# Splitting the square weight matrices by half slabs in sixteen steps in place of whole slabs in eight

**Profiler page.** How to read it: one execution, slowest core, us unless ns; L and a number is a source line. 1 busy time by engine, 2 the same in 40 slices (tenths; PEclk the granted TensorE clock), 3 DMA queues, 4 the chain that set the end, 5 groups by cost and what they waited for, 6 DMA issues and landing times.

```text
span 815.8 us, 15086 instructions
## 1 busy us (share of the span) xinstructions
PE 798.4 (98%) x5710; PEld 475.5 (58%) x5710; DVE 677.4 (83%) x1076; ACT 497.8 (61%) x740; POOL 83.7 (10%) x120
## 2 busy tenths in 40 slices
PE   8999999999999999999999999999999999999997
PEld 7444444444444444444444444456777676878976
DVE  5988888888888888788788878579898998978984
ACT  4856665566655665665665566251566775876863
POOL 0321222222211233300000000000000000000000
PEclk9999999999999999999999999999999999999999
DMA  9998988888898888888888884240639787885810
GB/s 370 270 312 287 269 299 268 275 272 246 242 253 278 276 263 248 242 248 267 271 270 265 239 236 147 61 203 1 273 141 388 283 324 297 300 319 185 336 54 27
DMA packets 124133, 199.98 MB, mean 245 GB/s; under 512 B 106802, under 2 KB 107314, under 8 KB 109108
## 3 DMA queue, kind: packets, MB, share of 16 engines
q1 hardware_dynamic: 123652, 198.54, 74.8%
q10 hardware_dynamic: 432, 0.79, 0.3%
HBM read 173.09 MB, written 0.52 MB: 213 GB/s over the span
## 4 chain that ended last, share of the span: by engine, by line
PE 71%; DVE 16%; issue 5%; ACT 5%; DMA 2%; DVEq 0%; ACTq 0%; SPq 0%
PE ps L1264 21%; PE ps L1236 21%; PE ps L1426 14%; PE ps L1470 5%; DVE cTl L788 4%; DVE cNl L793 2%; DVE cm L799 2%; ACT prob L540 2%; PE ps L1453 2%; DMA land<-wmats_dram 2%; DVE wl L914 1%; DVE acc L824 1%; ACT ph L537 1%; DVE pl L810 1%; PE ps L1193 1%
## 5 line engine op out<-in xcount | busy, mean ns | idle before, releaser
L1264 PE MATMUL ps<-cNh,pTh 128*128 128x512 f16 x392 | 148.6, 379 | 0.9 <-DMA pTl<-pl 0.9
L1264 PE MATMUL ps<-cNl,pTh 128*128 128x512 f16 x392 | 148.6, 379 | 0.0
L1264 PE MATMUL ps<-cNh,pTl 128*128 128x512 f16 x392 | 148.6, 379 | 0.0
L534 ACT ACTIVATE alpha<-dm 128x1 f32<-128x1 f32 x56 | 11.4, 203 | 190.3 <-DVE dm L805 190.3
L793 DVE TENSOR_TENSOR cNl<-rawN,cNh 128x1024 f16<-128x1024 f32 x112 | 122.9, 1098 | 0.0
L788 DVE TENSOR_TENSOR cTl<-rawT,cTh 128x896 f16<-128x896 f32 x112 | 120.5, 1116 | 0.1
L810 DVE TENSOR_TENSOR pl<-prob,ph 128x896 f16<-128x896 f32 x56 | 61.3, 1094 | 71.2 <-ACT prob L540 71.2
L914 DVE SCALAR_TENSOR_TENSOR wl<-wraw,wh 128x2048 f16<-128x2048 f32 (+1 forms) x53 | 118.5, 2242 | 0.1
L624 ACT ACTIVATE wh<-wraw 128x2048 f16<-128x2048 f32 x52 | 98.8, 1905 | 11.3 <-PE ps L1264 9.9
L525 ACT ACTIVATE cNh<-rawN 128x1024 f16<-128x1024 f32 x112 | 99.7, 941 | 0.4 <-PE ps L1264 0.4
L521 ACT ACTIVATE cTh<-rawT 128x896 f16<-128x896 f32 x112 | 99.7, 944 | 0.0
(11 more groups left out here) (248 smaller groups left out, 1272.1 us busy)
## 6 DMA issues: line engine op xcount, KB each, us to landing
wraw<-wexp_dram SPq DMA_DIRECT2D x60, 1024.0 KB, 6.4
rawT<-ctx_t_dram SPq DMA_DIRECT2D x28, 1792.0 KB, 7.5
rawN<-ctx_nat_dram SPq DMA_DIRECT2D x28, 1792.0 KB, 11.9
land<-wmats_dram SPq DMA_DIRECT2D x8, 512.0 KB, 12.6
wts<-wmats_dram SPq DMA_DIRECT2D x1, 1024.0 KB, 8.3
pTh<-ph SPq DMA_TRANSPOSE x56, 3.1
pTl<-pl SPq DMA_TRANSPOSE x56, 2.7
wts<-wmats_dram ACTq DMA_DIRECT2D x1, 512.0 KB, 7.2
```

The lines of the kernel that those rows point to most:

```text
L1264: last = mm(psO[:, b, :], p[:, t, b * P:(b + 1) * P], k[:, par, t], start=(t == 0 and p is pTh and k is cNh), stop=(t == KT - 1 and p is pTl))
```

**Old kernel.**

| | us |
|---|---|
| time, median of 3 runs | 819.27 (818.41 to 819.95) |
| the profiled execution | 817.94 |
| its span in the profile | 815.8 |
| TensorE (PE) busy | 798.4 (98%) |
| VectorE (DVE) busy | 677.4 (83%) |
| ScalarE (ACT) busy | 497.8 (61%) |
| GpSimd (POOL) busy | 83.7 (10%) |

**Computes.**

```python
x = x + xattn(ctx, ctx, layernorm(x), Wk, Wv, bv, Wq, bq, Wo, bo)   # softmax(q k^T / sqrt(512)) v, then Wo
x = x + attn(layernorm(x), W1, W2, bias, table)                     # y @ W1 + conv(y, table) @ W2 + bias
x = x + ffn(layernorm(x), router_w, expert_bias, w1, w3, w2, sw1, sw3, sw2)
```

**Modification.** The constant `FIRST` goes from 9 to 17. A slab is loaded in every odd step from 1 to 15 (before: in each of the steps 1 to 8), and each of the steps 1 to 16 splits half of one, 128 x 512. The load of a slab waits until both halves of the one before are split. The load of x1 moves from step 9 to step 17, and steps 9 to 16 are written out too for ScalarE and VectorE.

```diff
-FIRST = 9
+FIRST = 17
...
             def load_square(k):
-                need(sp, s_sql, k)
+                need(sp, s_sql, 2 * k)
                 c = 2 * (k % 2)
                 sp.dma_start(land[:], wmats[2 + k // 2][:, c:c + 2]).then_inc(s_land, 16)
...
                 if n == FIRST:
                     sp.dma_start(x1[:], tok_view(x)).then_inc(s_again, 16)
-                window(n, n % 2, more_t=(n < NG - 2), more_n=(n < NG - 1), square=n - 1 if n < FIRST else None)
+                window(n, n % 2, more_t=(n < NG - 2), more_n=(n < NG - 1), square=n // 2 if n < FIRST and n % 2 == 1 else None)
...
             def square_hi(k):
-                if k < 4:
+                if k < 2 * DC:
                     act.wait_ge(s_pe, 6)
-                act.wait_ge(s_land, 16 * k + 16)
-                c = 2 * (k % 2)
-                nc.scalar.activation(square(k // 2)[0][:, c:c + 2], land[:], ACT.Copy, scale=WSC).then_inc(s_sqh, 1)
+                act.wait_ge(s_land, 16 * (k // 2) + 16)
+                c = k % DC
+                nc.scalar.activation(square(k // DC)[0][:, c], land[:, c % 2], ACT.Copy, scale=WSC).then_inc(s_sqh, 1)
...
             def square_lo(k):
                 dve.wait_ge(s_sqh, k + 1)
-                c = 2 * (k % 2)
-                hi, lo = square(k // 2)
-                V.scalar_tensor_tensor(lo[:, c:c + 2].rearrange("p c n -> p (c n)"), land[:].rearrange("p c n -> p (c n)"),
-                                       WSC, hi[:, c:c + 2].rearrange("p c n -> p (c n)"), ALU.mult, ALU.subtract)\
-                    .then_inc(s_sql, 1)
+                c = k % DC
+                hi, lo = square(k // DC)
+                V.scalar_tensor_tensor(lo[:, c], land[:, c % 2], WSC, hi[:, c], ALU.mult, ALU.subtract).then_inc(s_sql, 1)
...
-            pe.wait_ge(s_sql, 8)
+            pe.wait_ge(s_sql, 4 * DC)
```

**Effect.** Run time stayed within half a per cent, down by 0.37%.

The changed kernel takes 816.18 us (median of 7 runs, 814.84 to 817.11), against 819.27 us before (818.41 to 820.49); the ratio is 0.9963 with a 95% interval of 0.9953 to 0.9973. The forecast was 816.2 us. The profiled execution took 816.47 us.

The account below looks back on a forecast made before the run. VectorE's chain was taken to bound whole-slab split steps, TensorE the others. Removing 5.0 us, less 1.4 us and up to 1.7 us allowed, gave 1.9 to 3.6 us; taking 3.1 us predicted 816.2 us, range 814.6 to 818.2 us.

Parts of the forecast that it names:

- VectorE's chain and not TensorE bounds a step with a whole-slab split, by 0.62 us: Attention loop, steps with a whole-slab split: VectorE's chain takes 18.76 us against TensorE's 18.14 us, an excess of 0.62 us.
- this cost 8 x 0.62 = 5.0 us: Attention loop before the change: eight steps with a whole-slab split each lose 0.62 us, 5.0 us that the change removes.
- sixteen half splits lose 1.4 us: First sixteen loop steps after the change: VectorE's chain at 18.23 us exceeds TensorE's by 0.09 us, costing 1.4 us.
- 1.7 us more allowed for late handoffs: Same sixteen steps: an estimated 0.1 us per step, because the two engines' limits lie so close that late handoffs show.
- The sum: Net gain over the loop: 1.9 us at the careful end, 3.6 us at the plain sum, 3.1 us taken.
- The way to the other side: Sixteen loop steps: each half split still costs 0.62 us, 9.9 us instead of 5.0, giving 824.2 us; slower overall had chance 0.06.
- the loads' pace: Slab loads in the loop: they keep size and number, with twice the time between them; no gain or loss was assigned.
- the later load of the residual rows: Residual rows' load in the loop: moves 512 KB to another step of the same kind; no gain or loss was assigned.

**Why the prediction came out.**

**The cause.** The gain is TensorE's waits for VectorE that are gone. In the kernel before, VectorE needed 18.76 us for a step with a whole-slab split and TensorE 18.14 us; from the fourth step to the tenth TensorE lost 3.4 us, waiting for the remainders that VectorE makes for the next scores. With half a slab per step VectorE needs 18.13 us and less, TensorE's scores wait for none of these remainders from the second step on, and the scores that began at 199.04 us begin at 196.10 us. The same kernel with the half-slab residual done twice (VectorE's step 18.76 to 18.82 us) took 826.44 us in place of 816.18 us, and the waits were back from the sixth step to the eighteenth.

**The step that VectorE's chain and not TensorE bounds a step with a whole-slab split, by 0.62 us:** right as a pace, and from the fifth step's scores on it is TensorE's pace too. It was read from the distance between two accumulations, 18.76 us, against 18.14 us of scores and values.

**The step that this cost 8 x 0.62 = 5.0 us:** too large; it was 3.4 us. A difference in pace is no wait as long as VectorE is ahead. After the split of the first step the remainders were still ready 1.27 us before the scores of the third step, of which 0.24 us is the handoff. So the other seven splits cost about 7 x 0.62 - (1.27 - 0.24) = 3.3 us, worked out after the fact, against the 3.4 us of the trace. The distance between VectorE's steps was taken as the distance between TensorE's; the starts of the scores, which would have shown it, were not read one by one.

**The step that sixteen half splits lose 1.4 us, with 1.7 us more allowed for late handoffs:** too large as well; they lose nothing. The instruction was sized rightly, 0.69 us forecast and 0.68 to 0.69 us measured for 512 elements a row, against 1.22 us for 1024. The Trainium skill's page "VectorE: DVE Perf Modes", in its section on the TRN2 errata, gives (N + 151)/0.96 ns for a float32 tensor_tensor of N elements; that makes 0.69 and 1.22 us (an estimate), and the trace agrees, for this scalar_tensor_tensor too. But the step fell by more than the instruction's 0.53 us, to 18.13 us and then 18.02 us, where 18.23 us was forecast. The trace shows where the rest lies: in the first of these steps VectorE's remainders of the transposed context (cTl) take 0.22 us less than before and its updates of the softmax's sum (den) 0.08 us less, and the remainders of the context for the values (cNl) 0.20 us more. These lengths go with the work of GpSimd that runs beside them (last section). Nothing in the forecast counted on that, so this part of the gain in pace is luck, and it puts VectorE just below TensorE's 18.14 us. What the forecast left out is again the lead: it is 2.4 us at the fourth step, where the kernel before had 0.5 us, and it grows to 4.6 us by the seventeenth. Even at 18.23 us the fourteen steps from the third to the seventeenth would have used only 14 x 0.09 = 1.3 us of a lead of 2.4 us (an estimate).

**The sum:** 3.1 us was forecast, and 819.27 - 816.18 = 3.09 us measured, since the two terms were too large with opposite sign: 5.0 - 1.9 by the forecast (1.9 is the 1.4 us and 0.5 us of the 1.7 us allowed), 3.4 - 0 by the trace. A further 0.4 us went the other way in the loop's start, where the first values waited 1.22 us for a transpose and not 0.88 us. So the close agreement is luck; what the runs bear out is the mechanism, that VectorE's slower step made TensorE wait.

**The way to the other side, that a half split delays its step as much as a whole one:** it did not happen. The reason given for it was that the handoff from ScalarE and not the length sets the delay; in the trace the half's residual starts with no idle time before it and takes 0.68 us. Nor does a delay of VectorE pass straight to TensorE. Even a whole slab delays no step while there is lead to spend: whole slabs in every other step took 816.38 us, the time of the changed kernel, though their lead had shrunk from 1.99 to 0.24 us by the seventeenth step. What counts is VectorE's time over several steps, not the length of one instruction. The lead shrank there though one whole residual takes no longer than two halves (1.14 against 1.20 us, from start to next start): other instructions of VectorE ran longer beside GpSimd.

**The other parts of the change:** the loads' pace is no cause, as the changed kernel with 512 KB more in every even step took 815.55 us; the later load of the residual rows is none either, 818.21 us by itself, against 818.75 us of the kernel before beside it, a ratio of 0.9997 (0.9986 to 1.0007). That steps 9 to 16 are written out was not tried by itself. The splits that made the scores wait before lie in the steps up to 8, which are written out in both kernels, from step 11 on no scores waited for VectorE in either, and the kernel with the residual done twice has steps 9 to 16 written out too and waits in nearly all of them.

**What to carry to other kernels.**

Where one engine feeds another step by step, compare the two paces, but charge a slower step only after the lead is used up: the cost is about (excess per step) x (steps) - (lead above the handoff), here 7 x 0.62 - 1.03 = 3.3 us, where 3.4 us was measured. Read the lead from the trace, step by step, as the time from the end of the producer's instruction to the start of its consumer. Extra work for a feeding engine can be spread by thinner pieces or by leaving steps out; both came to the same time here, and the lead told which of them had room left. Compare whole steps and not only the instruction that was changed: others can change their length when they come to run beside another engine's work.

**What the runs showed of the hardware.**

TensorE's granted clock fell in one profiled execution and not in the other, at the same place in the program and after the same idle time. By the view of stretches (us of the stretch, then busy time of PE, PEld, DVE, ACT, POOL, and PEclk), first before, then changed:

```profile
655.00:658.00 3.00, 1.33 (x41) 1.27 (x42) 3.00 (x7) 0.73 (x4) 0.00 (x0) 1.00 1.00 401
658.00:661.00 3.00, 3.00 (x42) 2.73 (x41) 2.94 (x6) 2.06 (x3) 0.00 (x0) 1.00 1.01 418
```

```profile
652.00:655.70 3.70, 1.93 (x49) 1.87 (x50) 3.70 (x7) 1.33 (x4) 0.00 (x0) 0.90 0.99 405
655.70:660.00 4.30, 4.30 (x39) 3.31 (x37) 4.17 (x6) 1.68 (x4) 0.00 (x0) 0.69 1.01 410
```

In both, TensorE is idle for about half of the stretch ahead. Then the clock stays at 1.00 (2.4 GHz) in the one and is 0.69 on average in the other, so partly at 1.2 GHz; a group of 24 matmuls took 3.97 us there and 2.62 us before. With the twelve small matmuls ahead of them, 0.80 in place of 0.51 us, that is 1.6 us which the profiled pair loses again behind the loop, so that the spans differ by only 1.1 us (815.8 and 814.7) while the loop gained 2.9 us. The Trainium skill's page "TensorE: Matmul & The Clock Gate", Part 1, says that at the start of a kernel the number of matmuls run at the lower clock varies from run to run of the same kernel; this pair, of two kernels with the same code there, shows such a difference in the middle of a program. A gain of 3 us is therefore better judged by the repeated times than by two spans.

GpSimd and VectorE slow each other. GpSimd's product of 128 x 128 (dtap) took 1604 ns on average after 972 ns, without any change to its work. In the changed kernel one of them runs from 82.96 to 85.00 us, beside VectorE's pair of remainders (82.76 to 84.84 us); before, one of 0.95 us began while VectorE ended another subtraction, and one at 119.03 us, while VectorE stood idle, took 0.38 us. The Trainium skill's "GPSIMD Engine Reference", section "Specifications", says that GpSimd's way to SBUF is shared with VectorE and contended by VectorE instructions with two SBUF inputs, as these are; the times agree. GpSimd's own delay cost nothing here, since it waits for TensorE between its products.

The other direction does count, as VectorE's instructions get longer too. In the kernel before, two of them beside GpSimd (start us, us):

```profile
83.93 0.43 POOL L510 TENSOR_TENSOR diagl<-dtap,diagh 128x128 f16<-128x128 f32 x1
84.08 2.23 DVE L788 TENSOR_TENSOR cTl<-rawT,cTh 128x896 f16<-128x896 f32 x2
...
138.61 1.15 POOL L510 TENSOR_TENSOR diagl<-dtap,diagh 128x128 f16<-128x128 f32 x1
139.39 0.38 DVE L817 SCALAR_TENSOR_TENSOR den<-den,alpha,rs 128x1 f32<-128x1 f32 x1
```

The cTl pair beside GpSimd's diagl takes 2.23 us; the next one that the scores wait for, at 102.83 us with nothing of GpSimd beside it, takes 2.08 us. The den update beside diagl takes 0.38 us; at 91.29 us in the changed kernel, with nothing of GpSimd beside it, 0.21 us. Beside dtap alone, as at 82.76 us in the changed kernel, the pair takes 2.08 us as well, so it matters which of GpSimd's instructions falls beside which of VectorE's. GpSimd's products end at about 343 us in the kernel before: a step of VectorE without a split, from a cTl pair to the same pair a step later, takes 17.87 us ahead of that (214.40 to 232.27 us) and 17.33 us behind it (347.94 to 365.27 us). No run took GpSimd's work out, so what the overlap costs TensorE was not measured.
